# A four-layer vision model on one core: a drain moved, constants streamed in more places, sums by image interleaved

### What does this kernel compute?

```python
x = x + attention_0(ln(x)); x = x + experts_0(ln(x))   # 8 experts, top 1 for each token, gelu
x = x + fourier_1(ln(x));   x = x + experts_1(ln(x))   # 3 experts, top 1 for each image, gelu
x = x + attention_2(ln(x)); x = x + experts_2(ln(x))   # 8 experts, top 2 for each token, gelu (tanh)
x = x + attention_3(ln(x)); x = x + experts_3(ln(x))   # 8 experts, top 2 for each token, relu

# attention: 12 heads of 16, with relative positions by line and column
attn = softmax(q*scale @ k.T + rel_h[..., None] + rel_w[..., None, :]); out = attn @ v @ proj + proj_b
# routing by image, layer 1
scores = softmax(mean(x, axis=1) @ Wg.T); sel = top_1(scores)
y = gelu(x @ W1[sel] + b1[sel]) @ W2[sel] + b2[sel]; out = y * scores[sel]
```

### What does the change do?

POOL drains behind its last indirect store, ahead of the first deviation. Constants are streamed into a scratch bank ahead of attention's first fill (8), behind each START fill of the relative positions (4), in attention's first eight steps (4 each), ahead of the sums by image (8), behind them (4) and behind the logits (20), and behind the last tile of layer 1's experts (12); the stream behind the last tile of layers 0 and 2 grows from 96 to 152 and from 136 to 200. The streams of attention's last steps write to the other bank. The sums by image run image by image, each pair of images as soon as its four tiles are normalised, where they ran behind all 32 tiles. In the routing by tokens two VectorE operations for the expert of each tile stand ahead of the copies of the map, where they stood behind them.

```diff
--- before.py
+++ after.py
@@ -664,8 +664,11 @@
                 ins.then_inc(s_PV, 1)
 
             pe.wait_ge(s_scaled, 2)
+            stream_idle(pe, chip, E[:, 0, 0:P], 8)
             for n in numbers[START]:
                 fill(n)
+                if fills[n][0] == "rel":
+                    stream_idle(pe, chip, E[:, 0, 0:P], 4)
             pe.wait_ge(s_pad, 2)
             for s in range(STEPS):
                 if s < UNITS:
@@ -681,8 +684,8 @@
                     weigh(w)
                 for n in numbers[s]:
                     fill(n)
-                if s >= UNITS + LAG:
-                    stream_idle(pe, chip, S[:, 0, 0:P], 4)
+                if s >= UNITS + LAG or s < LAG:
+                    stream_idle(pe, chip, E[:, 0, 0:P], 4)
 
 
 def route(chip, layer, experts, picks, xn, ex):
@@ -920,8 +923,11 @@
                     ins = dve.tensor_scalar(oh_tile[:, g % 2, j], chip.iota[0:T, 0:n_tiles], tile_of[:, n, t + j:t + j + 1],
                                             chip.codes[:, n, t + j:t + j + 1], ALU.is_equal, ALU.mult)
                 ins.then_inc(s_oh, 1)
+            step(dve.tensor_tensor(upto[:], chip.tile_no[0:1, 0:n_tiles].unsqueeze(2).broadcast_to([1, n_tiles, experts]),
+                                   ea[0:1].unsqueeze(1).broadcast_to([1, n_tiles, experts]), ALU.is_ge))
             dve.wait_ge(s_map, GROUPS)
             dve.tensor_copy(by_tile[:], logits[0:n_tiles, 0, 0:P]).then_inc(s_codes, 1)
+            step(dve.tensor_reduce(eid[:], upto[:], AX.X, ALU.add))
             dve.wait_ge(s_codes, 2)
             step(dve.tensor_copy(code[:], logits[:, 1, 0:n_tiles]))
             dve.tensor_copy(chip.dst[:, 0:n_tiles], code[:])
@@ -929,9 +935,6 @@
             step(dve.tensor_tensor(code[:], code[:], second[:], ALU.add))
             step(dve.tensor_copy(chip.src[:, 0:n_tiles], code[:]))
 
-            step(dve.tensor_tensor(upto[:], chip.tile_no[0:1, 0:n_tiles].unsqueeze(2).broadcast_to([1, n_tiles, experts]),
-                                   ea[0:1].unsqueeze(1).broadcast_to([1, n_tiles, experts]), ALU.is_ge))
-            step(dve.tensor_reduce(eid[:], upto[:], AX.X, ALU.add))
             step(dve.tensor_scalar(eid[:], eid[:], float(experts - 1), None, ALU.min))
             step(dve.tensor_copy(chip.eid[:, 0:n_tiles], eid[:]))
 
@@ -951,6 +954,7 @@
         eid = sb("eid", [1, B])
         means = ctx.enter_context(nc.psum_tensor(f"means_r{layer}", [KC, 2, 512], F32))
         logits = ctx.enter_context(nc.psum_tensor(f"logits_r{layer}", [T, 512], F32))
+        scratch = ctx.enter_context(nc.psum_tensor(f"scratch_r{layer}", [P, P], F32))
         block = ctx.enter_context(nc.Block())
 
         @block.sync
@@ -960,17 +964,21 @@
 
         @block.tensor
         def _(pe):
-            pe.wait_ge(s_xn, NT // 4)
-            for kt in range(2):
-                for b in range(B):
+            stream_idle(pe, chip, scratch[:], 8)
+            for b in range(B):
+                if b % 2 == 0:
+                    pe.wait_ge(s_xn, b // 2 + 1)
+                for kt in range(2):
                     for h in range(2):
                         ins = pe.matmul(means[:, kt, b:b + 1], xn[:, 2 * b + h, kt * KC:(kt + 1) * KC], chip.share[0:T, 0:1],
                                         start=h == 0, stop=h == 1)
             ins.then_inc(s_sum, 1)
+            stream_idle(pe, chip, scratch[:], 4)
             pe.wait_ge(s_prod, 1)
             for kt in range(2):
                 ins = pe.matmul(logits[:, 0:NE], chip.ones[0:KC, 0:T], prod[:, kt].rearrange("p b e -> p (b e)"), start=kt == 0, stop=kt == 1)
             ins.then_inc(s_logit, 1)
+            stream_idle(pe, chip, scratch[:], 20)
 
         @block.scalar
         def _(act):
@@ -1109,6 +1117,7 @@
                     pool.wait_ge(s_out, 16 * (i + 1))
                     pool.sem_inc(s_stored, 1)
                 if out is None:
+                    pool.drain()
                     for k in range(NT // PER):
                         chip.invert_deviations(k * PER, PER, MIXER_EPS, s_moments, s_spread, k + 1)
         else:
@@ -1173,7 +1182,9 @@
                 else:
                     result(i, k)
             if picks and out is None:
-                stream_idle(pe, chip, scratch[:], 56 + 40 * picks)
+                stream_idle(pe, chip, scratch[:], 104 + 48 * picks)
+            if xn is not None:
+                stream_idle(pe, chip, scratch[:], 12)
 
         @block.scalar
         def _(act):
```

### Where does the old version spend its time?

How to read it: one execution, slowest core, us unless ns; L and a number is a source line. 1 busy time by engine, 2 the same in 40 slices (tenths; PEclk the granted TensorE clock), 3 DMA queues, 4 the chain that set the end, 5 groups by cost and what they waited for, 6 DMA issues and landing times. The chain is left out here.

```text
span 2600.8 us, 58331 instructions
## 1 busy us (share of the span) xinstructions
PE 2354.4 (91%) x22227; PEld 1945.2 (75%) x22228; DVE 1200.1 (46%) x2805; ACT 968.2 (37%) x1610; POOL 488.3 (19%) x557
## 2 busy tenths in 40 slices
PE   6999999999596998999999899995999999999994
PEld 3767676899575995667766799995666767799993
DVE  4655555322553443655655522226565554722224
ACT  3354453353011443344453244440455353133331
POOL 2100000443100111000000434432010101234441
PEclk9899899999796998899999999997899999999997
DMA  5000005111002102000005121114100001511114
GB/s 144 2 8 8 9 8 163 61 39 51 29 0 87 36 14 63 2 8 9 8 9 164 51 76 39 39 35 114 25 9 8 8 9 26 172 37 39 39 39 127
DMA packets 67331, 118.11 MB, mean 45 GB/s; under 512 B 10088, under 2 KB 58430, under 8 KB 65878
## 3 DMA queue, kind: packets, MB, share of 16 engines
q1 hardware_dynamic: 52346, 84.95, 11.9%
q0 software_dynamic: 13920, 28.34, 3.5%
q10 hardware_dynamic: 896, 2.41, 0.3%
HBM read 72.16 MB, written 23.79 MB: 37 GB/s over the span
## 5 line engine op out<-in xcount | busy, mean ns | idle before, releaser
L1137 PE MATMUL pH_f<-xT_f,own_f 96*128 96x128 f32 (+3 forms) x4224 | 502.3, 275 | 2.0 <-DVE xT_f L1216 2.0
L1137 PEld LDWEIGHTS pH_f<-xT_f,own_f 96*128 96x128 f32 (+1 forms) x4224 | 487.0, 191 | 3.0 <-DVE xT_f L1216 2.9
L486 ACT ACTIVATE pt_a<-E_a 98x784 f32<-98x784 f32 x288 | 237.4, 824 | 389.6 <-PE E_a L649 389.6
L1146 PE MATMUL pY_f<-w,hT_f 128*128 (+1 forms) x2112 | 373.0, 326 | 3.0 <-DVE y_f L1227 3.0
L519 DVE TENSOR_REDUCE nm_a<-S_a 98x4 f32<-98x784 f32 x288 | 280.1, 973 | 193.7 <-PE S_a L637 188.3
L1146 PEld LDWEIGHTS pY_f<-w,hT_f 128*128 128x128 f32 (+1 forms) x2112 | 338.0, 185 | 4.2 <-issue 4.2
L1187 ACT ACTIVATE hT_f<-pH_f 128x384 f32<-128x384 f32 (+1 forms) x352 | 168.1, 478 | 459.6 <-PE pH_f L1137 459.6
L637 PE MATMUL S_a<-ka_a,qa_a 64*98 64x196 f32 x2304 | 275.5, 360 | 31.1 <-DVE qa_a L415 15.9
L637 PEld LDWEIGHTS S_a<-ka_a,qa_a 64*98 64x98 f32 x2304 | 176.4, 168 | 108.7 <-issue 66.5
L1227 DVE TENSOR_TENSOR y_f<-pY_f,b 128x192 f32<-128x192 f32 (+1 forms) x176 | 63.0, 358 | 402.1 <-PE pY_f L1146 397.6
L649 PE MATMUL E_a<-qa_a,ka_a 64*98 64x196 f32 x2304 | 245.0, 331 | 2.1 <-ACT pt_a L486 2.1
(11 more groups left out here) (188 smaller groups left out, 2890.0 us busy)
## 6 DMA issues: line engine op xcount, KB each, us to landing
w<-in_L_w_dram SPq DMA_DIRECT2D x6, 4608.0 KB
got_f<-expert_rows_out SPq DMA_DIRECT2D x40, 294.0 KB
ka_a<-onehot SPq DMA_DIRECT2D x6, 1568.0 KB
ka_a<-kT_a SPq DMA_DIRECT2D x72, 98.0 KB, 2.9
expert_rows_in<-xn SPq DMA_DIRECT2D x3, 2352.0 KB
rel<-in_L_rel_dram SPq DMA_DIRECT2D x3, 1792.0 KB
w<-in_L_w_dram SPq DMA_DIRECT2D x2, 1728.0 KB
res<-in_x_dram SPq DMA_DIRECT2D x4, 588.0 KB
```

Of the source, the lines that this page charges most:

```text
L486: act.activation(pt[:, u % 4], E[:, :, 0:DUO], ACT.Exp).then_inc(s_exp, 1)
L1137: ins = pe.matmul(pH[:, k % 2, g, j * rows:(j + 1) * rows], own[0:kk, k % 2, kt, f:f + P], xT[0:kk, k % 2, kt], start=kt == 0, stop=kt == 1)
L1146: ins = pe.matmul(pY[:, 0:C], hT[:, k % 2, j], w2[:, bass.ds(e * (KF * C) + j * C, C)], start=j == 0, stop=j == KF - 1)
```

### How long did it take before?

| | |
|---|---|
| median of 3 runs | 2599.68 us (2599.63 to 2604.32) |
| profiled execution: own time / span | 2602.82 us / 2600.8 us |
| mean granted TensorE clock | 0.946 |
| busy: PE / DVE / ACT / POOL | 91% / 46% / 37% / 19% |

### Did it help?

Run time went down by 0.91%.

The changed kernel takes 2576.56 us (median of 6 runs, 2570.82 to 2583.84), the kernel before 2601.93 us (median of 6). The ratio is 0.9909, 95% interval 0.9885 to 0.9932: faster by 0.9%, about 24 us. One of the six executions before, of 2817.66 us, is a slow one, and the ratio leaves it out. The profiled execution took 2572.30 us, its span is 2570.5 us, and the mean granted clock rose from 0.946 to 0.978.

The account below looks back on a forecast made before the run. TensorE, busy 91% of the span, was taken to bound the long stages, the change acting mainly at seams and the clock behind them. Savings 8 + 3.5 + 3 + 12 + 2 = 28.5 us give 2571 us, between 2558 and 2590.

Parts of the forecast that it names:

- the term for the sums: Layer 1's routing: sums by image, started by pairs, end about 7 us earlier; constants give back about 4; 3 us saved.
- that for attention: Attention's starts and first units: streaming raises the clock sooner than the granted 0.50; about 12 us net saved.
- The seams: Ends of layer 2's and layer 0's experts: POOL's drain moved behind the last store saves 8 us and 3.5 us.
- The order in the routing by tokens: Routing by tokens: the new order of operations gives 2 us more.
- The forecast's strongest rival: Attention's first units: clock stays at half, 64 constants added in each of three cost some 35 us; 2619 us; slower 0.05.

### Why was the prediction right, and where its steps were wrong?

**The main cause is the drain and the order of the sums.** POOL's drain behind its indirect transfers moved to where POOL was idle (with it alone the two stages are 15.0 us shorter), and TensorE sums the images while VectorE still normalises (alone 9.2 us of its stage). With these two edits alone the kernel takes 2576.19 us (ratio 0.9884), the whole change 2576.56 us (0.9909), and all the streams without them 2599.86 us (0.9984). So on top of the two edits the streams gave nothing that these runs show. The two ratios would multiply to 0.9868, 11 us better than the whole change's 0.9909; where those went stays open. The forecast of 2571 us and the measured 2576.56 us agree in part by luck: the term for the sums was 7 us too small, and that for attention at least as much too large.

**The seams: mechanism right, size right to a few microseconds.** A seam is the gap between two stages, at which all engines wait for one. The forecast read the 10.2 us and 6.7 us between POOL's last rstd and the next stage as POOL's drain of its indirect transfers, and put 11.5 us on moving it. With the drain alone moved, the two experts stages were 5.6 and 9.4 us shorter, 15.0 us in all: the drain at the block's end fell from 6.4 and 10.3 us to 1.13 us (nearly all of it the wait for the last rstd, 1.04 us), and the moved part of 5.28 and 9.20 us ran while VectorE added rows. I had left 2 to 3 us of each seam; 1.2 and 1.0 us stayed there. In the whole change the same stages fell by 5.0 and 7.3 us: layer 0's longer stream of constants ends 1.3 us behind POOL, and layer 2's seam is 9.2 us shorter but the routing ahead of it ran 2 us longer in that trace (the same 2 us stand in the trace with only the order of the sums changed, so the drain is not their cause).

**The sums by image: mechanism right, size a third of what was measured.** The forecast took the sums to last 19.3 us, from a row that begins inside them and holds 120 of their 128 matmuls; they last 20.6 us. It had them end 7 us earlier and gave 4 us of it back to the constants behind them, 3 us net. With the order alone they ended 9.6 us earlier and the stage was 9.2 us shorter; in the whole change 10.7 us and 10.0 us. The term was mis-sized twice. VectorE needs 10.9 us for its tiles and TensorE 20.6 us for its sums at half clock, so all of the tiles' time but the first group's is hidden, 9.6 us. And the constants' cost behind the sums (1.2 us ahead of the logits, 1.7 us at the block's end) is met by 2.3 us at the experts' start, where the same 24 matmul records of constants take 2.9 us at full clock in place of 5.2.

**Attention: wrong.** The forecast was 12 us net from the warmer clock at the starts and in the first units. The streams alone give about 4 us in the whole kernel. The six attention stages with them take 390.6 us in the mean (388.3 to 396.0), the fifteen in the five traces without them 392.3 us (389.2 to 394.8): 1.8 us each, within their scatter. At the starts the eight constants put the first fill 3.3 us later in layers 0 and 3, and the first fill of the positions came where it came before (31.8 us into the stage against 31.1, and 32.0 against 32.2). In layer 2 it came 6.7 us earlier, but with the drain alone it came 6.1 us earlier too, with not one instruction there changed: the half clock of 24 us that I read at that start was one execution's. In the first units the streams bring the clock to 1.00 and cost what that gives: from the first fill of the positions to the ninth maximum 38.5, 38.5 and 38.6 us with them, and a mean of 37.3 us (34.7 to 40.2) in the 15 attentions of the five traces without. My reading of it, which no run separates: the 64 constants take 14.3 us of TensorE even at full clock (0.224 us each), and the stretch is 1.2 us longer than the mean without them. So the full clock and TensorE's idle time, 4.3 us of layer 3's 34.7 us before, gave back some 13 us, an estimate, and that is less than the constants took.

**The order in the routing by tokens: next to nothing.** The forecast gave 2 us for two VectorE operations taken off the end of the stage. They did leave it, yet the stage's end is TensorE's. Timeline of the end of layer 0's routing, before:

```profile
466.29 0.25 PE L781 MATMUL logits_r<-ident,by_tile_r 32*128 32x32 f32 x1 [0.37 <-DVE by_tile_r L924]
...
466.47 2.86 PE L152 MATMUL turned_r<-iota,ident 128*96 128x128 f32 x24
...
468.63 0.17 DVE L936 CAST eid<-eid_r 1x32 int32<-1x32 f32 x1
469.76 0.48 DVE L1235 MEMSET xT_f<- 97x512 f32 x1 [0.96 <-PEq L707]
```

And after:

```profile
461.14 0.24 PE L784 MATMUL logits_r<-ident,by_tile_r 32*128 32x32 f32 x1 [0.44 <-DVE by_tile_r L929]
461.32 2.86 PE L152 MATMUL turned_r<-iota,ident 128*96 128x128 f32 x24
...
462.66 0.17 DVE L939 CAST eid<-eid_r 1x32 int32<-1x32 f32 x1
464.61 0.48 DVE L1246 MEMSET xT_f<- 97x512 f32 x1 [1.78 <-PEq L710]
```

From the last transpose to the next block's first operation it is 3.47 us in both, and the twelve constants (24 records) end behind VectorE in both; VectorE only waits 0.8 us longer. In layers 2 and 3 the same stretch went from 3.71 to 3.49 us, so the whole edit is worth 0.4 us. The row was in the trace before. No run has this edit by itself.

**The forecast's strongest rival** had the first units stay at half clock, and the added constants cost some 35 us there. The first units ran at granted clock 1.00, and the stretch up to the ninth maximum was 1.2 us longer in each attention.

**What stays open.** Between the 57th and the 65th row maximum attention takes either 32.7 us or about 37.5 us, with a stretch at half clock in the longer ones. In the 15 attentions without streams nine took 37.5 us and one 35.9; in the six with streams none did (32.7 to 34.7). Two of these six were longer elsewhere: from the ninth to the 57th maximum they took 176.4 and 174.7 us, where all fifteen without streams took 173.1 or 173.2. This suggests that the streams shift or avoid the fall of the clock, and it was not separated from chance. Single executions of one kernel differ by up to 0.8% (2577.86 to 2598.75 us with the drain alone); this stretch may be a part of that, which no run shows, and it is why stages, not spans, were compared.

### What carries over to other kernels?

At every barrier, look for the queue's own operations (a drain has a line and a duration, though it is not counted as busy) and ask whether they could run while their engine has nothing to do. Overlap two engines' work before warming the one: the clock's mean rose from 0.951 to 0.978 between two kernels of the same time. An operation taken from a block's end gains nothing until you have seen which engine ends the block.

### What did the runs show of the hardware that was not expected?

- A drain of POOL behind indirect transfers takes time in proportion to them even when all of them have long landed: 5.28 us for 32 gathers and 32 stores, 9.20 us for 56 and 56. In the kernel before, layer 2's began 38.8 us after SyncE had started to load the rows back (1759.98 to 1798.80 us), which waits for every store, and it took its full time still. A second drain behind the first took 1.13 us, of which 1.04 us is the last rstd that it waits for; the one behind the Fourier layer, which has no indirect transfers, took 1.13 us as well. No run separates the gathers from the stores.
- Time at half clock is more than the time lost by it. The mean granted clock gives 281 us at half clock in the kernel before (2 x (1 - 0.946) x 2600.8) and 151 us with the streams alone (2 x (1 - 0.971) x 2599.5). The Trainium skill, page "TensorE: Matmul & The Clock Gate", section "HAM oscillation — how this bites in real kernels", prices the extra wall time at throttled time x (1 - 1.2/2.4). By that page the difference would be worth 65 us, an estimate. The measured ratio of 0.9984 is 4 us. In the kernel before, TensorE was idle in 74 of its 281 us at half clock, where no matmul could lose by it. With the streams alone TensorE's busy time without the constants fell by 57 us (2202.1 to 2145.2), near the page's figure, but the constants that brought the clock took 103 us more (255.1 against 152.3). So here the clock gave TensorE time back, and the kernel's time did not follow it; the 4 us are net of the constants.
- A TensorE that is busy all the time is not at full clock for that. With only the order of the sums changed it stayed at 0.50 through the sums, busy in every microsecond:

```profile
801.90:822.50 20.60, 20.60 (x128) 20.52 (x128) 8.73 (x28) 0.00 (x0) 0.00 (x0) 0.50 0.65 188
```
